# One f16 weight with the slot's number in its bits, in place of two weights, in the node table of a graph network

## The edit

The slot's index, 128*tile + partition, is added to 113*1024 as an integer and shifted left by 13 bits. Read as a float this has exponent and mantissa that f16 holds exactly. The weight `place` carries it, so one one-hot, one Relu and one product per half table do what two did. In the main phase the found number's bits are shifted right by 13 again in place of a cast, and the offset is subtracted.

```diff
--- before.py
+++ after.py
@@ -41,6 +41,8 @@
 FAR = 1e30
 NOWHERE = float(1 << 20)
 BEYOND = 32768.0
+CODE = 113 << 10
+CODE_SHIFT = 13
 LEAD = 12
 SHARED = 8
 XRING = 4
@@ -202,7 +204,7 @@
         io=K["sb"]("iota_f16", [P, LO], F16, outer),
         shi=K["sb"]("shi", [P, TILES], F32, outer), slo=K["sb"]("slo", [P, TILES], F32, outer),
         dhi=K["sb"]("dhi", [P, TILES], F32, outer), dlo=K["sb"]("dlo", [P, TILES], F32, outer),
-        w1=K["sb"]("w1", [P, TILES], F32, outer), w2=K["sb"]("w2", [P, TILES], F32, outer),
+        place=K["sb"]("place", [P, TILES], F32, outer),
         xin=K["sb"]("xin", [P, XRING, 2 * W], F32, outer))
     held = Phase(nc)
     H["landed"] = sems(nc, held, "fr", f"xs_in:{XRING} xd_in:{XRING}")
@@ -218,7 +220,7 @@
         io = sb("io_i", [P, LO], I32)
         tn = sb("tn_i", [P, TILES], I32)
         pn = sb("pn_i", [P, 1], I32)
-        tnf = sb("tn_f", [P, TILES])
+        code = sb("code_i", [P, TILES], I32)
         pnf = sb("pn_f", [P, 1])
         mid_i, mid = sb("mid_i", [P, 2], I32), sb("mid_f", [P, 2])
         crossp = sb("cross_p", [P, 1])
@@ -271,7 +273,7 @@
                 link(v.tensor_copy(turn_rows[0:64, :], C["ident"][0:64, :]))
                 link(v.tensor_tensor(C["center"][:, :], C["center"][:, :], C["ident"][:, :], ALU.add))
                 link(v.tensor_copy(H["io"][:, :], io[:, :]))
-                link(v.tensor_copy(tnf[:, :], tn[:, :]))
+                link(v.tensor_scalar(code[:, :], tn[:, :], CODE_SHIFT, None, ALU.logical_shift_left))
                 link(v.tensor_copy(pnf[:, :], pn[:, :]))
                 v.wait_ge(s["named"], 6 * 16)
                 link(v.tensor_copy(ef0[0:64, 0:2, :], ed[0:64, 0:2, :]))
@@ -347,8 +349,7 @@
                     link(v.tensor_copy(hi[:, :], hl[:, 1, :]))
                 link(v.scalar_tensor_tensor(C["look"][:, :], H["shi"][:, :], float(LO), H["slo"][:, :], ALU.mult, ALU.add))
                 link(v.tensor_copy(C["scat"][:, :], tf[:, 2, :]))
-                link(v.tensor_tensor(H["w1"][:, :], tf[:, 3, :], tnf[:, :], ALU.mult))
-                link(v.tensor_scalar(H["w2"][:, :], tf[:, 3, :], pnf[:, 0:1], None, ALU.mult))
+                link(v.tensor_tensor(H["place"][:, :], tf[:, 3, :], code[:, :].bitcast(F32), ALU.mult))
                 link(v.tensor_scalar(H["dhi"][:, :], H["dhi"][:, :], -1.0, None, ALU.mult))
                 v.wait_ge(s["act"], 2)
                 link(v.reciprocal(C["fB"][:, :], root[:, 0, :]))
@@ -379,7 +380,7 @@
                 g.affine_select(out=turn_rows[:, :], in_=turn_rows[:, :], compare_op=ALU.not_equal, fill=1.0,
                                 base=-(64 + KP - 1), pattern=[[1, P]], channel_multiplier=1).then_inc(s["pool"], 1)
                 g.iota(io[:, :], pattern=[[1, LO]], base=0, channel_multiplier=0).then_inc(s["pool"], 1)
-                g.iota(tn[:, :], pattern=[[P, TILES]], base=P, channel_multiplier=0).then_inc(s["pool"], 1)
+                g.iota(tn[:, :], pattern=[[P, TILES]], base=CODE, channel_multiplier=1).then_inc(s["pool"], 1)
                 g.iota(pn[:, :], pattern=[[0, 1]], base=0, channel_multiplier=1).then_inc(s["pool"], 1)
                 bound = limit(g, "x_limit_i", N)
                 g.wait_ge(s["v"], mark["columns"])
@@ -539,7 +540,7 @@
         def sb(name, shape, dt=F32):
             return ctx.enter_context(nc.sbuf_tensor(f"fr_{name}", shape, dt))
         s_hi, s_lo = sb("s_hi", [P, R, HI], F16), sb("s_lo", [P, R, LO], F16)
-        d_h1, d_h2 = sb("d_h1", [P, RH, HI], F16), sb("d_h2", [P, RH, HI], F16)
+        d_hi = sb("d_hi", [P, RH, HI], F16)
         d_far = sb("d_far", [P, 2, HI], F16)
         d_lo = sb("d_lo", [P, R, LO], F16)
         tab, deg = sb("tab", [HI, 2, HALF, 2]), sb("deg", [HI, 2, HALF])
@@ -700,14 +701,12 @@
                 def count(t):
                     k, kd = t % R, t % RH
                     pe.wait_ge(s["hot"], t + 1)
-                    pe.wait_ge(s["hot_d"], 2 * t + 2)
+                    pe.wait_ge(s["hot_d"], t + 1)
                     for m in range(2):
                         part = slice(m * HALF, m * HALF + HALF)
                         pe.matmul(bank[m][:, 0:HALF], s_hi[:, k, :], s_lo[:, k, part], start=t == 0,
                                   stop=t == TILES - 1, skip_group_check=True)
-                        pe.matmul(bank[2 + m][:, 0:HALF], d_h1[:, kd, :], d_lo[:, k, part], start=t == 0,
-                                  stop=False, skip_group_check=True)
-                        last = pe.matmul(bank[2 + m][:, 0:HALF], d_h2[:, kd, :], d_lo[:, k, part], start=False,
+                        last = pe.matmul(bank[2 + m][:, 0:HALF], d_hi[:, kd, :], d_lo[:, k, part], start=t == 0,
                                          stop=t == TILES - 1, skip_group_check=True)
                     last.then_inc(s["counted"], 1)
 
@@ -777,15 +776,14 @@
 
                     k, c = t % RH, slice(t, t + 1)
                     if t >= 2:
-                        act.wait_ge(s["hot_d"], 2 * t - 2)
+                        act.wait_ge(s["hot_d"], t - 1)
                     act.activation(d_far[:, t % 2, :], H["io"][:, 0:HI], ACT.Square, bias=H["dhi"][:, c]) \
                         .then_inc(s["far"], 1)
                     act.wait_ge(s["far"], t + 1)
                     if t >= RH:
                         act.wait_ge(s["counted"], t - RH + 1)
-                    for a, weight in ((d_h1, H["w1"]), (d_h2, H["w2"])):
-                        act.activation(a[:, k, :], d_far[:, t % 2, :], ACT.Relu, bias=weight[:, c], scale=-BEYOND) \
-                            .then_inc(s["hot_d"], 1)
+                    act.activation(d_hi[:, k, :], d_far[:, t % 2, :], ACT.Relu, bias=H["place"][:, c], scale=-BEYOND) \
+                        .then_inc(s["hot_d"], 1)
 
                 def copies(g):
                     w = w_of(g)
@@ -1668,14 +1666,15 @@
                     link(v.tensor_copy(C["osc"][:, :], C["found"][:, :, 1]))
                     link(v.tensor_copy(val[:, 0, :], C["found"][:, :, 0]))
                     link(v.tensor_scalar(none[:, 0, :], val[:, 0, :], 0.0, NOWHERE, ALU.is_equal, ALU.mult))
-                    link(v.tensor_copy(vi[:, :], val[:, 0, :]))
+                    link(v.tensor_scalar(vi[:, :], val[:, 0, :].bitcast(I32), CODE_SHIFT, None, ALU.logical_shift_right))
                     link(v.tensor_scalar(wi[:, :], vi[:, :], P - 1, None, ALU.bitwise_and))
                     link(v.tensor_copy(partn[:, 0, :], wi[:, :]))
                     link(v.tensor_scalar(wi[:, :], vi[:, :], 7, None, ALU.logical_shift_right))
                     link(v.tensor_copy(hi[:, 0, :], wi[:, :]))
                     link(v.scalar_tensor_tensor(partn[:, 0, :], partn[:, 0, :], float(TILES), hi[:, 0, :],
                                                 ALU.mult, ALU.add))
-                    link(v.scalar_tensor_tensor(C["addr"][:, :], partn[:, 0, :], -1.0, none[:, 0, :], ALU.add, ALU.add))
+                    link(v.scalar_tensor_tensor(C["addr"][:, :], partn[:, 0, :], -float(CODE // P), none[:, 0, :],
+                                                ALU.add, ALU.add))
                     mark["addr"] = done[0]
                     for half in range(2):
                         link(v.tensor_copy(pad[:, :, 64 * half:64 * half + ROWS], by_tile(C["osc"][:, :], half)))
```

## The computation

```python
edge_index = jnp.stack([src, dst])
h = jnp.maximum(_layernorm(x, axis=-1), 0.0)
x = x + _L0_gnn_ref(h, edge_attr_32, src, dst, ...)    # attention over the edges of a target
h = jnp.maximum(_layernorm(x, axis=-1), 0.0)
x = x + _L1_gnn_ref(h, src, dst, ...)                  # scaled by out_deg[src], in_deg[dst]
h = jnp.maximum(_layernorm(x, axis=-1), 0.0)
x = x + _L2_gnn_ref(h, edge_index, ...)                # two convolutions, relu between
h = jnp.maximum(_layernorm(x, axis=-1), 0.0)
x = x + _L3_gnn_ref(h, edge_index, ...)                # two convolutions, relu between
```

```python
def _L1_gnn_ref(feat, src, dst, fc_w, fc_b):
    out_deg = jnp.clip(jax.ops.segment_sum(ones, src, num_segments=N_NODES), 1.0)
    in_deg = jnp.clip(jax.ops.segment_sum(ones, dst, num_segments=N_NODES), 1.0)
    h = (feat @ fc_w.T + fc_b) * (out_deg ** (-0.5))[:, None]
    agg = jax.ops.segment_sum(h[src], dst, num_segments=N_NODES)
    return agg * (in_deg ** (-0.5))[:, None] + feat
```

## Baseline

| what | before |
|---|---|
| median of 3 runs | 2589.44 us (2588.61 to 2593.02) |
| the profiled execution's own time, and its span | 2593.79 us, 2592.0 us |
| busy in the span: PE, DVE, ACT, POOL | 1803.3, 1878.5, 1299.5, 1839.4 us |
| front, 43 to 535 us: PE, DVE, ACT, POOL busy; PEclk | 391.17, 419.67, 317.46, 378.75 us; 0.92 |
| end of the front, 535 to 575 us: the same | 25.98, 12.89, 12.02, 19.82 us; 0.78 |
| softmax, 575 to 600 us: the same | 5.35, 14.04, 0.42, 14.14 us; 0.50 |

### One profiled run, no edit

One profiled execution on the slowest core, in us unless ns is written; L12 is line 12 of the kernel. 1 busy time (PEld: TensorE's weight loads), 2 busy tenths in 40 slices (PEclk: granted clock), 3 DMA queues, 4 the chain that ended last, 5 costly groups with the idle time before them and its releaser, 6 DMA issues.

```text
span 2592.0 us, 26059 instructions
## 1 busy us (share of the span) xinstructions
PE 1803.3 (70%) x6414; PEld 871.0 (34%) x6414; DVE 1878.5 (72%) x3056; ACT 1299.5 (50%) x2694; POOL 1839.4 (71%) x1775
## 2 busy tenths in 40 slices
PE   3888877765885588877888778768888788860000
PEld 1333433322443244333444334433444344430000
DVE  7999987647887378987888688887888799960000
ACT  2766665523775355545666455545565466630000
POOL 5777777757777777737766477747766476777776
PEclk9999999976998799979999899879999899985555
DMA  2344433235776254433343355653334344440000
GB/s 64 107 125 116 118 107 83 69 84 144 225 228 202 93 164 136 136 122 99 112 122 111 100 176 184 189 178 106 113 111 123 112 129 126 139 136 22 23 22 20
DMA packets 240170, 309.75 MB, mean 120 GB/s; under 512 B 86875, under 2 KB 102389, under 8 KB 239896
## 3 DMA queue, kind: packets, MB, share of 16 engines
q1 hardware_dynamic: 183576, 281.76, 34.1%
q0 software_dynamic: 56448, 26.34, 6.0%
HBM read 188.24 MB, written 144.91 MB: 129 GB/s over the span
## 4 chain that ended last, share of the span: by engine, by line
PE 22%; DVE 19%; POOL 18%; issue 11%; ACT 4%; DMA 1%; DVEq 0%; SPq 0%; POOLq 0%; ACTq 0%
POOL mn_ring L515 10%; POOL out_dram L1882 7%; PE bank L1185 5%; DVE mn_total L1566 4%; PE bank L1189 4%; PE bank L1194 4%; DVE bank L1410 3%; PE bank L1927 3%; PE bank L1199 3%; DVE node_h L1391 3%; PE bank L1179 3%; DVE mn_scaled L1582 2%; DVE node_h L1435 2%; ACT node_square L1312 1%; DVE mn_h L1645 1%
## 5 line engine op out<-in xcount | busy, mean ns | idle before, releaser
L515 POOL DMA_INDIRECT mn_ring<-slot_rows,addr_i x980 | 1012.4, 1033 | 459.9 <-issue 285.9
L1185 PE MATMUL bank<-node_x,center 128*128 128x512 f32 x492 | 253.7, 630 | 132.6 <-DVE node_h L1391 128.0
L1312 ACT ACTIVATE node_square<-bank 128x512 f32<-128x512 f32 x246 | 145.7, 592 | 270.0 <-PE bank L1185 269.9
L515 POOL DMA_INDIRECT found<-node_table,look_i x196 | 220.4, 1124 | 84.7 <-issue 61.9
L1194 PE MATMUL bank<-node_h,wconv 128*128 128x512 f32 x492 | 267.0, 626 | 0.3 <-DVE mn_sums L1700 0.3
L1189 PE MATMUL bank<-node_square,mean 128*128 128x512 f32 x492 | 261.2, 613 | 3.3 <-ACT node_std L1291 2.6
L515 POOL DMA_INDIRECT xin<-in_x_dram,src_i x196 | 205.4, 1048 | 71.7 <-issue 59.4
L515 POOL DMA_INDIRECT xin<-in_x_dram,dst_i x196 | 206.5, 1053 | 63.4 <-issue 59.4
L1306 ACT ACTIVATE node_act<-bank,bias 128x512 f32<-128x512 f32 x246 | 168.3, 684 | 153.7 <-PE bank L1194 153.5
L1882 POOL DMA_INDIRECT out_dram<-keep,scat_i x196 | 192.6, 982 | 62.4 <-issue 62.4
L1199 PE MATMUL bank<-node_act,wconv 128*128 128x512 f32 x442 | 230.2, 603 | 1.7 <-ACT node_act L1306 1.7
(11 more groups left out here) (334 smaller groups left out, 3860.2 us busy)
## 6 DMA issues: line engine op xcount, KB each, us to landing
mn_ring<-local SPq DMA_DIRECT2D x120, 256.0 KB, 4.4
out_dram<-node_rows SPq DMA_DIRECT2D x98, 256.0 KB, 3.3
mn_rin<-res SPq DMA_DIRECT2D x96, 256.0 KB, 3.7
local<-node_rows SPq DMA_DIRECT2D x96, 256.0 KB, 2.0
slot_rows<-keep SPq DMA_DIRECT2D x96, 256.0 KB
mn_fcol<-f_rows SPq DMA_DIRECT2D x192, 128.0 KB, 4.2
res<-mn_x SPq DMA_DIRECT2D x72, 256.0 KB, 2.8
node_x_in<-in_x_dram SPq DMA_DIRECT2D x64, 256.0 KB
```

The costliest lines, as they stand in the source:

```text
L515: return eng.indirect_dma_start(out=dest, out_offset=None, in_=table, in_offset=bass.IndirectOffsetOnAxis(ap=index, axis=0), bounds_check= ...
L1185: pe.matmul(bank[i][:, :], C["center"][:, :], src, start=True, stop=True).then_inc(s["centered"][i], 1)
L1312: act.activation(nd.square[:, i - 1, :], bank[i][:, :], ACT.Square).then_inc(s["squared"][i], 1)
```

## Timing with the edit

Change in run time: +0.21%.

| | before | after |
|---|---|---|
| median, first comparison | 2591.48 us (17 runs) | 2597.84 us (17 runs, 2592.57 to 2600.64) |
| ratio, 95% interval | | 1.0021 [1.0013, 1.0028] |
| the profiled execution's own time, and its span | 2593.79, 2592.0 us | 2593.96, 2592.2 us |
| front, 50 to 549 us: PE, DVE, ACT, POOL busy | 398.50, 423.89, 320.67, 386.61 us | 351.42, 415.68, 265.29, 387.38 us |
| mean granted TensorE clock over that stretch, share of full speed | 0.91 | 0.87 |

The kernel became slower, by 5 to 6 us (5.4 by the ratio, 6.4 by the medians), though TensorE and ScalarE each shed some 50 us of work in the front. The two profiled executions took the same time within 0.2 us, so their totals say nothing; what repeats in them has to be found by stages.

A forecast was written before the change was run, and what follows sets the result against it. The prediction took GpSimd's row gathers to bound the front, so only the index phase counted: 2589.44 - 0.35 = 2589.1 us. It forecast 2589.0 us, range 2585.5 to 2592.5, with chance 0.86 for the same.

The forecast's parts named there:

- the base: Whole kernel: the forecast sum started from 2589.44 us for the kernel before.
- What bounds the front: Front: GpSimd's row gathers bind it, waiting only for their own issue, 115.8 us in 380 pieces; other engines keep up.
- The gathers' distance: Front, 50.74 to 549.21 us: row gathers stand 1.30 us apart; VectorE's overlapping work hardly changes, nothing releases a gather.
- The clock: Front: TensorE's clock may fall from 0.92 towards 0.50, 5 us per group hit, five making 2614 us; slower chance 0.06.
- The index phase: Ahead of reciprocals and barrier: one multiplication of 0.32 to 0.37 us less, so gathers resume 0.35 us earlier.
- The front's end: End of the front: the first lookup stands behind the last row gather anyway, with the table counted at 536 us.
- The counting: Front: 392 of 1176 counting matmuls go, yet counting is off the path at both ends, so nothing is gained.
- The decoding of the found slot: Conversion of the found slot: same number of VectorE operations, a shift in place of a cast.

## Looking back

### Why the prediction was wrong

The forecast was no change, 2589.0 us, on the ground that the front is bound by GpSimd's row gathers and that the change takes work only from engines that wait for them. It came out 0.2 to 0.3% slower, ratios 1.0021 [1.0013, 1.0028] and, repeated, 1.0030 [1.0019, 1.0041].

Of the 8.8 us between 2589.0 and the 2597.84 us measured, 2.0 are the base: the three executions of before that the sum started from have their median at 2589.44 us, the 17 beside after at 2591.48.

**What bounds the front: right.** For its row gathers GpSimd waited 115.8 us before and 115.9 us after, each time only for its own issue. The 392 products and 196 Relus left TensorE and ScalarE, and none of it shortened the front.

**The gathers' distance: the step that failed.** The prediction put them 1.30 us apart and said that VectorE's overlapping work "hardly changes", so that their pace could not. They stood 1.358 us apart in the trace of before ((549.21 - 50.74) / 367), and the difference, 21 us over the front, was the cost of meeting VectorE's operations: a term that the prediction put at nothing. VectorE's busy time did hardly change (423.89 and 415.68 us from 50 to 549 us). What changed was when it pauses. With six products a tile TensorE held part of VectorE's one-hot comparisons to 1.0 us a tile; with four it did so less, the mean step from one tile's comparisons to the next tile's fell from 0.877 to 0.837 us, and the gathers' distance rose to 1.368 us. In two traces of each kernel the first table lookup came at 558.6 us before and at 562.6 us after, as means: 4.0 us, where the ratios make 5 to 8 us.

**The main cause, and how far it is shown.** Comparisons that run back to back hold up the gathers that meet them: the gathers' time over 0.995 us each rose from 17.1 and 17.2 us to 20.2 and 19.8 us under comparisons, in two traces of each kernel, and from 4.0 and 2.5 to 4.6 and 4.8 us under additions, and no gather that met neither was held. The direction is shown by one wait put into the kernel after, which gives VectorE a gap behind each tile's comparisons and leaves every engine's instructions as they are: the kernel took 2588.81 us, ratio 0.9988 [0.9977, 0.9998], and the first lookup came 6.8 us earlier than after. Under comparisons the gathers' excess fell from 20.2 to 6.5 us. Part of that was taken back, since more gathers then started under an addition (10.9 us in place of 4.6). With the third product put back as a multiplication by zeros the lookup came at 559.97 us and the step at 0.862 us, with the spare Relu put back at 562.03 us and 0.846 us, so it is TensorE's load more than ScalarE's that set the gaps. The times of these two tell less than their fronts: 1.0017 [1.0008, 1.0026] and 1.0015 [1.0006, 1.0024], both still slower than before. Rings of six tiles in the kernel before shortened the step to 0.855 us and lost nothing, so step and loss are not in proportion. With the two source comparisons left out the front gained 5.4 us where 10 to 18 had been expected, since more gathers then started under an addition and were held by that (15.1 us). The amount is a matter of what is running when a gather starts; only the direction was shown.

**The clock, the prediction's way to slower: right in sign, wrong in mechanism.** The prediction named a lower TensorE clock as the strongest way to a slower kernel. The mean granted clock of the front, 50 to 549 us, did fall, from 0.91 to 0.87 of full speed (0.85 in the second trace). It cost nothing that can be seen: no gather waited for TensorE, with the products put back the front's clock was again 0.92 while the ratio was still 1.0017, and with one pause a tile it stayed at 0.87 while the kernel took 2588.81 us.

**The index phase: mis-sized.** One multiplication less was to start the gathers 0.35 us earlier. They started 0.11 us earlier: `dhi` was negated at 38.74 us in place of 38.79, the operations ahead having run 0.3 us later: four of them took 0.34 to 0.43 us where most take 0.26, against one before. In the second traces the gain was 0.08 us. Why they took longer is open.

**The front's end: right in its outcome.** The prediction had the first lookup stand behind the last row gather. It stood 9.10 us behind its end, waiting for the stored table (8.61 us after). The table in turn waited for ScalarE, which first had to finish the last but one group, and so for that group's gathers. The counting was off this path, as predicted; but so were the last eight gathers.

**The decoding of the found slot: right.** It has as many operations as before; from the last lookup to the first gather of a slot row it took 5.81 us before and 5.85 us after in the first traces.

**What stays open.** With products and Relu both put back the front was within 1.1 us of before, and the ratio was 1.0012 [1.0002, 1.0022] against 1.0004 [0.9993, 1.0015] of the kernel before against itself. So one to three of the microseconds may lie outside the front's gathers; but from the first lookup to the end both traces of after were shorter than those of before (2029.7 and 2027.2 against 2032.6 and 2030.5 us). The traced executions can't settle it: those of after took 2593.96 and 2591.74 us where the medians are 2597.84 and 2598.66, and in total they were only 0.2 and 1.4 us slower than those of before. Executions of one and the same kernel differ by 10 us. So what a typical execution of after loses behind the front's end, if anything, is not shown.

### What to carry to other kernels

An engine that waits for nothing is not yet undisturbed: divide its stretch by its instructions and compare with the shortest distance before calling its pace fixed (1.358 us against 1.30 here, 21 us). Taking work off an engine that is not the bottleneck changes the pauses of those that waited for it; where the bottleneck is GpSimd issuing DMAs, VectorE's pauses are worth something: here one wait for its own result behind a group of f16 comparisons gave back more than the change had lost. The same trace also says when to stop: a second pause brought the gathers nothing and made VectorE late. And a change that moves gathers off one kind of operation can move them onto another, so count what they pay under each.

### What the runs showed of the hardware

- In the front a row gather of GpSimd takes 1.00 us alone and mostly up to 1.36 us (once 1.39) where it meets a row of f16 comparisons without gaps; with a gap behind every third comparison, 1.00 to 1.12 us (once 1.19), and then the comparison is at times the longer one (0.50 to 0.57 us against 0.42).
- An addition of two f32 operands in SBUF holds a gather that starts while it runs: the gather ends 0.87 us behind the addition, up to 1.51 us in all after the change. A gather that starts before the addition is not held (1.00 us at most, in 40 cases after the change). The gather takes its row numbers from a column in SBUF; that it is this read that waits is an argument, no run shows it. The Trainium skill says in "SBUF — State Buffer", section "Who interferes with whom", that such an operation contends with GpSimd's reads and that a reduction never contends on trn2; the trace agrees: after the change 35 gathers ran wholly under a reduction and took 0.99 to 1.00 us each.
- Means of a kernel's gathers repeat between executions to 0.004 us (1.053 and 1.049 before, 1.063 and 1.063 after), which is finer than the totals, whose runs spread over 10 us.
